# Sixteen of 64 weight chunks stored as bf16 during layer 0 and loaded through another queue; narrower, later loads where the expert rows are combined

### Which function is being tuned?

```python
x = L0_attn_x                                        # 8 x 2048 x 1024, f32
# layer 0: a chunked state-space block, then 8 experts, 2 for each token
x = x + L0_attn(layernorm(x))
xt = layernorm(x).reshape(-1, 1024)
top_logits, top_idx = top_k(xt @ w_gate.T, 2)
gates = one_hot(top_idx) * softmax(top_logits)
for e in range(8):
    h = xt @ w_in[e].T                               # w_in:  8 x 4096 x 1024
    y = y + gates[:, e:e + 1] * (h @ w_out[e].T)     # w_out: 8 x 1024 x 4096
x = x + y
# layer 1: attention with a distance bias, then a low-rank feed-forward block
x = x + L1_attn(layernorm(x))
x = x + L1_ffn(layernorm(x))
```

### What was edited?

Sixteen chunks, every fourth one (3, 7, ..., 63), are copied as bf16 to DRAM while layer 0 runs: GpSimd issues the 32 copies, DRAM to DRAM, behind its `ipw` loads, two for each of 12 loads and one for each of the next 8. Where one of these chunks is due, SP loads it from that copy; GpSimd loads the other 48 as before. The 32 scatters are spread over the 12 chunks among 12 to 27 that are still GpSimd's. In the combine, a tile's gathers wait until those of two tiles before it have landed, and x1 loads of 12 of the tiles wait for more tiles to be done: tiles 12 to 15 for 1, 2, 3 and 4 (before: none), tiles 0 to 7 for 3 to 10 (before: 0 to 4).

```diff
+    wbf = nc.dram_tensor("wbf", [16, 2, 128, 4096], BF16, kind="Internal").ap()
         # pe_experts
-                if dt == 0:
-                    pe.wait_ge(ch_ld[c % 3], 32 * (c // 3 + 1))
+                if dt == 0 and c % 4 == 3:
+                    pe.wait_ge(cb_ld, 32 * (c // 4 + 1))
+                elif dt == 0:
+                    pe.wait_ge(ch_ld[c % 3], 32 * len([i for i in range(c % 3, c + 1, 3)
+                                                       if i % 4 != 3]))
+        def sp_chunk(sp, c):
+
+            sp.wait_ge(p_mm, (c - 2) * 8)
+            sp.dma_start(out=win[c % 3][:].rearrange("p a d -> p (a d)"), in_=wbf[c // 4, 0]
+                         ).then_inc(cb_ld, 16)
+            sp.dma_start(out=wout[c % 3][:].rearrange("p a d -> p (a d)"), in_=wbf[c // 4, 1]
+                         ).then_inc(cb_ld, 16)
         # sp_layers
+            sp.wait_ge(wb_st, 16 * 32)
+            sp_chunk(sp, 3)
             sp.wait_ge(rt_z, 1)
             sp.dma_start(out=idx_dram.rearrange("(p r) c -> p (r c)", p=128), in_=zeros[:]
                          ).then_inc(z_st, 16)
+            for c in range(7, 35, 4):
+                sp_chunk(sp, c)
             sp.wait_ge(sc_st, 16 * 32)
...
+            for c in range(35, 64, 4):
+                sp_chunk(sp, c)
+        SCATTER = {c: [] for c in range(12, 28) if c % 4 != 3}
+        for i in range(32):
+            SCATTER[list(SCATTER)[i * 12 // 32]].append((i // 2, i % 2))
         # pool_layers, behind the load of ipw piece m
+                if m >= 4:
+                    lo = 2 * (m - 4) if m < 16 else m + 8
+                    for i in range(lo, lo + (2 if m < 16 else 1)):
+                        e, k = divmod(4 * (i // 2) + 3, 8)
+                        src = W[("w_in", "w_outT")[i % 2]][e, k * 512:(k + 1) * 512, :]
+                        pool.dma_start(out=wbf[i // 2, i % 2],
+                                       in_=src.rearrange("(p a) d -> p (a d)", p=128)
+                                       ).then_inc(wb_st, 16)
             for c in range(64):
                 e, k = divmod(c, 8)
+                if c % 4 == 3:
+                    continue
...
-                    tt = c - 12
-                    for r in range(2):
+                    for tt, r in SCATTER[c]:
         # sp_attention
             for i in list(range(12, 16)) + list(range(8)):
-                if i < 8:
-                    sp.wait_ge(c_ad, (i + 1) // 2)
+                sp.wait_ge(c_ad, i - 11 if i >= 12 else i + 3)
                 sp.dma_start(out=x2_tile(i), in_=spill[:, i, :]).then_inc(x_ld[i], 16)
         # pool_attention
                 if n >= 4:
                     pool.wait_ge(c_ad, n - 3)
+                if n >= 2:
+                    pool.wait_ge(yb_ld[(n - 2) % 4], 32 * ((n - 2) // 4 + 1))
                 for r in range(2):
                     pool.indirect_dma_start(
                         out=yb[:, n % 4, r, :], out_offset=None, in_=yg_dram,
```

More of the change, by code:

```diff
@@ L486, in build_program @@
         z_st, sc_st, ix_ld = sem("z_st"), sem("sc_st"), sem("ix_ld")
+        wb_st, cb_ld = sem("wb_st"), sem("cb_ld")
         xg_ld = [sem("xg_ld%d" % i) for i in range(4)]
@@ L1351, in pool_layers @@
                     pool.wait_ge(o_mm, NT)
-                elif c >= 3:
+                elif c > 3:
                     pool.wait_ge(p_mm, (c - 2) * 8)
```

### Where does the old version spend its time?

One profiled execution on the slowest core, in us unless ns is written; L12 is line 12 of the kernel. 1 busy time (PEld: TensorE's weight loads), 2 busy tenths in 40 slices (PEclk: granted clock), 3 DMA queues, 4 the chain that ended last, 5 costly groups with the idle time before them and its releaser, 6 DMA issues.

```text
span 2427.4 us, 43348 instructions; the slowest of 8 cores (2390.7 to 2427.4 us)
## 1 busy us (share of the span) xinstructions
PE 2198.9 (91%) x15576; PEld 1110.8 (46%) x15576; DVE 1401.6 (58%) x1967; ACT 953.8 (39%) x1175; POOL 265.2 (11%) x307
## 2 busy tenths in 40 slices
PE   3899997899999989999999999747899999978998
PEld 2455554444444434444444445323555555544443
DVE  5455555648575556657575721174677777777322
ACT  4455553330101100010101012235678888884665
POOL 0000000000122210000000122133000000005400
PEclk9999997999999989999999999967999999999999
DMA  5131150878899887989899676694211110016012
GB/s 162 18 53 23 19 82 16 281 165 146 154 154 152 159 150 125 154 150 153 152 153 155 115 210 200 192 331 147 61 48 48 48 48 2 35 37 165 1 59 81
DMA packets 62473, 279.64 MB, mean 115 GB/s; under 512 B 13552, under 2 KB 14464, under 8 KB 44096
## 3 DMA queue, kind: packets, MB, share of 16 engines
q0 software_dynamic: 32944, 183.57, 41.7%
q1 hardware_dynamic: 26304, 89.02, 10.3%
q10 hardware_dynamic: 3024, 4.29, 0.5%
HBM read 386.94 MB, written 46.19 MB: 178 GB/s over the span
## 4 chain that ended last, share of the span: by engine, by line
PE 74%; ACT 8%; DVE 6%; DMA 5%; issue 4%; DVEq 2%; ACTq 0%; POOL 0%; SPq 0%; POOLq 0%
PE pG L1069 12%; PE pY L1069 12%; PE pR L1069 12%; ACT eS L1612 5%; PE pR L581 5%; PE pY L1520 3%; PE pR L587 3%; PE pT L1454 3%; PE pS L1454 3%; PE pY L1821 2%; PE pR L1501 2%; PE pG L1501 2%; PE pY L1095 2%; PE pG L1095 2%; PE pR L1095 2%
## 5 line engine op out<-in xcount | busy, mean ns | idle before, releaser
L1642 DVE TENSOR_TENSOR eS<-eS,toep 128x1024 bf16<-128x1024 bf16 (+2 forms) x456 | 302.8, 674 | 145.0 <-ACT eS L1612 143.2
L1069 PE MATMUL pG<-wout,win 128*128 128x512 bf16 x1360 | 324.2, 382 | 13.0 <-DMA wout<-w_outT 11.9
L1069 PE MATMUL pY<-wout,win 128*128 128x512 bf16 x1368 | 324.8, 380 | 0.8 <-DVE xres L1027 0.6
L1069 PE MATMUL pR<-wout,win 128*128 128x512 bf16 x1368 | 323.2, 379 | 0.0
L1612 ACT ACTIVATE eS<-pG 128x1024 bf16<-128x1024 f32 (+3 forms) x228 | 228.7, 1003 | 41.6 <-PE pG L1501 37.5
L1612 ACT ACTIVATE eS<-pR 128x1024 bf16<-128x1024 f32 (+2 forms) x228 | 224.2, 983 | 43.2 <-PE pR L1501 39.8
L1283 DVE TENSOR_TENSOR wacc<-pG,wacc 128x1024 f32<-128x1024 f32 x128 | 156.8, 1225 | 106.4 <-PE pG L1069 105.0
L1283 DVE TENSOR_TENSOR wacc<-pY,wacc 128x1024 f32<-128x1024 f32 x128 | 156.8, 1225 | 104.2 <-PE pY L1069 103.0
L1069 PEld LDWEIGHTS pG<-wout,win 128*128 128x128 bf16 x1360 | 133.4, 98 | 174.8 <-issue 16.6
L1069 PEld LDWEIGHTS pY<-wout,win 128*128 128x128 bf16 x1368 | 134.1, 98 | 164.2 <-issue 5.1
L1283 DVE TENSOR_TENSOR wacc<-pR,wacc 128x1024 f32<-128x1024 f32 x128 | 156.8, 1225 | 89.3 <-PE pR L1069 87.3
(11 more groups left out here) (293 smaller groups left out, 2952.0 us busy)
## 6 DMA issues: line engine op xcount, KB each, us to landing
win<-w_in POOLq DMA_DIRECT2D x64, 1024.0 KB, 9.9
wout<-w_outT POOLq DMA_DIRECT2D x64, 1024.0 KB, 14.9
yg<-yst SPq DMA_DIRECT2D x39, 512.0 KB, 3.0
toep<-toep SPq DMA_DIRECT2D x8, 1984.0 KB, 9.1
xs<-x SPq DMA_DIRECT2D x16, 512.0 KB, 15.1
xres<-x SPq DMA_DIRECT2D x4, 2048.0 KB, 21.0
spill<-xres SPq DMA_DIRECT2D x16, 512.0 KB, 10.1
out<-xres SPq DMA_DIRECT2D x16, 512.0 KB, 2.7
```

The costliest lines, as they stand in the source:

```text
L1069: ins = pe.matmul(acc[n % 3][:, nh * 512:(nh + 1) * 512], win[c % 3][:, a, dt * 128:(dt + 1) * 128], wout[c % 3][:, a, nh * 512:(nh + 1) * ...
L1642: dve.tensor_tensor(es, es, toep[:, p % 2, :, off + lo:off + hi], ALU.mult).then_inc(sc_al, 1)
```

### How long did it take before?

| what | value |
|---|---|
| time, median of 3 runs | 2422.13 us (2416.58 to 2725.88) |
| profiled execution: time, span of its slowest core (7) | 2428.95 us, 2427.4 us |
| spans of the other cores (0 to 6) | 2418.4, 2409.6, 2423.6, 2390.8, 2390.7, 2417.3, 2396.8 us |
| TensorE busy from 800 to 1000 us, core 3 and core 7 | 199.91 and 188.08 us |
| TensorE busy from 120 to 300 us, core 7 | 58.33, 58.85 and 58.38 of each 60 us |
| `win<-w_in`, `wout<-w_outT`: 64 loads each, 1024 KB, issue to landing | 9.9 and 14.9 us (median) |
| `yb<-yg`: 32 gathers, issue to landing | 12.1 us (median) |
| `ipw` issues of GpSimd from 145 us on | one each 12 to 14.5 us |
| TensorE, VectorE, ScalarE busy, whole span | 91%, 58%, 39% |

### What did the forecast say?

The prediction took TensorE to bound the kernel in the weight chunks and summed 2422 - 15 (hole) - 3 (lesser waits) - 6 (combine) = 2398 us, with layer 0 costing nothing; it predicted 2397 us, range 2377 to 2422.

### Faster or slower?

Change in run time: +2.0%.

The kernel became slower by 2%: 2467.45 and 2469.10 us against 2416.58 to 2422.13 us, ratio 1.0205 (95% interval 1.0183 to 1.0227).

The account below looks back on a forecast made before the run.

Parts of the forecast that it names:

- What bounds the chunks: In the weight chunks TensorE is the bound, busy 880 of 895 us on core 7; DMA engines fall from 0.86 to about 0.76.
- the one hole: In core 7's chunks, 11.9 us without work, then two late units; 15 us lost in all, expected to go.
- The combine: First tile waits 12.85 us; with two tiles' gathers in flight, some 6 us sooner; VectorE and TensorE pace later tiles.
- That the copies cost layer 0 nothing: In layer 0 two copies take about 12 to 14 us, come every 12 to 14.5 us, with three ipw pieces in hand.
- The way to a slower kernel: Layer 0 rival: copies at half rate queue over 100 us, three pieces cover about 40; about 2460 us; chance 0.05.
- The hole's price: In the chunks, 15 us to be gained on core 7, with 3 us more for lesser waits.
- cores without the hole: Cores with no such gap in the chunks gain only the 6 us of the combine, from 2391 to 2385 us.

### Why was the prediction wrong?

- **What bounds the chunks, and that the change frees them: right.** The forecast said that TensorE bounds the 64 weight chunks and that the one hole, a late load, would go. The chunks now take 892.8 us on core 7, 15.4 less than the 908.2 before, and 890 to 893 on all cores; in the mean of the cores they take 6.1 us less. The DMA engines' share fell from 0.86 to 0.72 (forecast: about 0.76, where seven eighths of 0.86 are 0.75).
- **The combine: the size right, one step of the way not.** The forecast said that the first gathers would land some 6 us sooner, and that VectorE and TensorE would pace the later tiles. The first gathers landed in 5.75 us in place of 12.85, the stage became 6.4 us shorter on core 7, and with the combine's edit alone the kernel took 2415.68 us, ratio 0.9974 (0.9964 to 0.9983): the 6 us that were forecast. But the later tiles are now paced by their gathers too: two more waits for them, of 7.59 and 8.19 us, stand in the chain. Counted from the issue of the first gather, VectorE's first add starts 7.1 us sooner than before, and ScalarE's work on the second pair of tiles 5.0 us sooner (after 30.9 us in place of 35.9).
- **That the copies cost layer 0 nothing: wrong, and this step decided the outcome.** The forecast took the rate of a copy from the chunk loads, 12 to 14 us for a pair, and concluded that the queue would just keep up. But the chunk loads read DRAM and write SBUF, and the copies read DRAM and write DRAM. With the DMA engines full in the same stage, copies into SBUF ran at 171 GB/s, where a pair takes 12 us as forecast, and the same copies into DRAM at 116. A pair of copies then takes 18 us, with an `ipw` load 20, where layer 0 frees a piece every 12 to 14.5 us. By these figures each of twelve pieces leaves about 6 to 8 us in the queue; three pieces in hand cover the first 40 or so, and then TensorE runs at the queue's pace: 39.5 us of standing still on core 7, and 14 us more for matmuls at the lower clock after each wait, for which the forecast had no term. It had none either for the load of `opw` (the weights of layer 0's output projection, 2 MB), which stands in the same queue in both kernels: the `ipw` load issued just ahead of it, at 130.7 us, landed after 27.2 us, the next one, issued at 144.4 us, after 46.9. The chunks started 56.8 us later.
- **The main cause of the slower kernel is the backlog of these copies in the queue of the `ipw` loads, and it is shown from both sides.** The 32 copies added to the kernel before, with nothing read from them, made it 2472.32 us against 2416.43; the same copies sent to SBUF made it 2416.84; and with one copy behind each `ipw` load in place of two, ten chunks stored in place of sixteen, the wait for `ipw` was gone and the kernel took 2412.57 us, ratio 0.9964 (0.9951 to 0.9976), faster than before the change. Writing the copies as separate rows cut each into 96 more packets and did not change their rate (114 to 115 GB/s, 2472.7 us in one execution), so it is not how a copy is cut.
- **Why a copy into DRAM is slower: argued, not shown.** An element of a copy into SBUF is 4 bytes read from DRAM; of a copy into DRAM 4 bytes read and 2 written. So 171 GB/s landed in SBUF are 342 GB/s of DRAM traffic, and 116 landed in DRAM are 335 to 348 (the lower figure takes out the `ipw` loads, at most 0.26 of each 2.36 MB, which do not write DRAM). The two agree within 2%, as if what was full were a path to memory on which reads and writes add up, and not a fixed number of copied bytes for a second. The Trainium skill gives a core's share of the memory bandwidth in "HBM Reference", Specifications (TRN2): about 358 GB/s when both cores of a pair stream. The traffic of these two runs, 335 to 348 GB/s, agrees with it within 7%. The DMA engines were as full in both runs (1.02 and 1.03), so writes to DRAM that cost the engines themselves more time would look the same here; the two were not told apart.
- **The way to a slower kernel was named, at a chance of 0.05.** The forecast's rival was just this, copies at half the rate and 2460 us. They did not have to be that slow: at 116 to 118 GB/s, about three quarters of the 151 to 162 that cast loads reach in layer 0 of the kernel before (from 340 to 360 us), they already cost 57 us, because the estimate had left no room at all between 12 to 14 us of copying and 12 to 14.5 us of time. That 2460 came close to 2468 is in part luck: at half the rate twelve pairs of 24 to 28 us, due every 12 to 14.5 us, would leave 114 to 192 us in the queue, of which the sum took 100. The time fell outside the range of 2377 to 2422 us.
- **The hole's price was also too high for the time.** 18 us were put down for the hole and lesser waits. The kernel with ten stored chunks, without a hole, took only 3 us less than the kernel with the combine's edit alone, which has a hole of 10.1 us. The price was read from one core of one execution; the time is that of the slowest core of each execution. Without the hole the stage behind it is longer (chunks to the last expert block: 155.9 us in the mean of the cores with ten chunks, 153.6 before; up to 159.1 on one core). What makes that stage longer was not tried. The forecast took 2391 us, the span of core 3, for cores without the hole; but in the same execution cores 0 and 5, with holes of 2.5 and 2.0 us, had spans of 2418.4 and 2417.3 us, against 2427.4 us of core 7: that execution could gain some 9 us from core 7's hole, and not 15. The two lines show these holes (timelines of TensorE before, core 0 and then core 5).

```profile
894.05 2.63 PE L1069 MATMUL pG<-wout,win 128*128 128x512 bf16 x8 [2.52 <-DMA wout<-w_outT]
894.32 1.89 PE L1069 MATMUL pG<-wout,win 128*128 128x512 bf16 x8 [2.00 <-DMA wout<-w_outT]
```

### What carries over to other kernels?

Before work is moved into a stage whose engines or queues look idle, price it by a row with the same source and the same target: here the same copies landed 171 GB/s in SBUF and 116 GB/s in DRAM, and the chunk loads, which write SBUF, were no price for them. When loads that feed the bounding engine stand in the same queue behind such copies, compare the time of what is put ahead of each load with the time between loads, and if the two are equal within the error of the estimate, count on a backlog. One copy for each load (11 us of work in 13 us) was free; two (20 us) cost 57 us.

### What did the runs show of the hardware?

- Cast copies from DRAM with the DMA engines full: 170 and 171 GB/s landed in SBUF (130 to 280 us), 114 to 118 GB/s landed in DRAM (200 to 360 us), the latter whether cut into more pieces or fewer.
- After a wait of 7.37 us TensorE came back slower: its next eight matmuls took 3.46 us in place of 1.89, and the granted clock of the stretch from 200 to 280 us was 0.85, a mean of its two levels (1.2 and 2.4 GHz), where it had been 1.00 before the change. Over eight such waits the line paid 14 us on top of 39.5 of waiting.
- DMA engines busy 0.73 to 0.75 of the time with copies and loads beside TensorE's work in layer 0 left TensorE as busy as without the copies (78.15 of 80 us, 78.16 before, from 200 to 280 us). So did DMA engines full with copies into SBUF (1.03; 78.16 of 80 us).
